# First cross attention of a decoder: row maxima taken two batches ahead, clears moved, and two small attentions written out without their copies

**Profile.** The page is one execution under the profiler, slowest core; times in us unless marked ns, Lnnn a source line. Parts: engine busy times, 40 slices in busy tenths (PEclk is TensorE's granted clock), DMA queues, the critical chain, the costliest instruction groups (busy, mean ns, idle before and its releaser), DMA issues.

```text
span 1063.9 us, 16702 instructions
## 1 busy us (share of the span) xinstructions
PE 937.6 (88%) x5558; PEld 561.1 (53%) x5558; DVE 697.7 (66%) x1083; ACT 589.8 (55%) x1165; POOL 411.9 (39%) x263
## 2 busy tenths in 40 slices
PE   6679989996699899989987888999999999998776
PEld 3335545552155444544543544777777776765444
DVE  3689879986878667777315544678668668752352
ACT  3467768763466666666844773444543453443344
POOL 2597666643101110110001110457757767665001
PEclk9899999996599989999999997799999999999998
DMA  2267677849389866696203001111100100000010
GB/s 65 96 260 269 208 254 235 308 161 162 83 177 136 112 89 104 106 131 85 43 1 109 18 16 56 29 45 41 56 28 28 56 28 0 29 1 1 4 36 24
DMA packets 51396, 98.09 MB, mean 92 GB/s; under 512 B 13937, under 2 KB 27729, under 8 KB 51202
## 3 DMA queue, kind: packets, MB, share of 16 engines
q1 hardware_dynamic: 45394, 74.24, 31.4%
q10 hardware_dynamic: 5936, 23.00, 5.9%
HBM read 78.01 MB, written 16.68 MB: 89 GB/s over the span
## 4 chain that ended last, share of the span: by engine, by line
PE 58%; DVE 7%; ACT 6%; issue 4%; POOL 2%; DMA 1%; SPq 1%; ACTq 0%; POOLq 0%; DVEq 0%
PE ps L1481 10%; PE ps L1504 10%; PE ps L885 7%; PE ps L861 7%; PE ps L831 6%; PE ps L1448 4%; PE ps L915 3%; DVE arena L1000 2%; PE ps L1213 2%; ACT arena L1315 2%; PE ps L1461 1%; POOL arena L1593 1%; DMA arena<-arena 1%; PE ps L1522 1%; DVE arena L1264 1%
## 5 line engine op out<-in xcount | busy, mean ns | idle before, releaser
L1593 POOL TENSOR_TENSOR arena<-arena 128x800 f32<-128x800 f32 x96 | 185.0, 1927 | 112.9 <-ACT arena L1565 112.1
L941 ACT ACTIVATE arena<-ps 128x400 f32<-128x400 f32 (+1 forms) x384 | 168.0, 503 | 81.5 <-PE ps L885 80.3
L980 DVE TENSOR_REDUCE arena<-ps 128x1 f32<-128x512 f32 (+3 forms) x273 | 163.2, 652 | 63.0 <-PE ps L831 58.7
L1565 ACT ACTIVATE arena<-arena 128x400 f32<-128x400 f32 x192 | 101.0, 536 | 133.4 <-DVE arena L1623 133.2
L1623 DVE TENSOR_TENSOR arena<-ps,arena 128x400 f32<-128x400 f32 x192 | 106.3, 568 | 89.0 <-PE ps L1504 88.9
L1481 PE MATMUL ps<-arena 128*128 128x400 f32 (+1 forms) x384 | 150.6, 501 | 0.4 <-issue 0.4
L885 PE MATMUL ps<-arena 97*128 97x200 bf16 (+1 forms) x768 | 122.6, 256 | 20.9 <-DMA arena<-arena 15.8
L582 POOL TENSOR_TENSOR arena<-arena 128x800 f32<-128x800 f32 x63 | 118.5, 1896 | 43.2 <-DVE arena L690 26.7
L831 PE MATMUL ps<-arena 128*128 128x512 bf16 (+3 forms) x312 | 125.1, 411 | 10.0 <-DVE arena L1000 5.2
L690 DVE TENSOR_TENSOR_SCAN arena<-ps,arena 128x400 f32<-128x400 f32 x128 | 119.6, 977 | 20.7 <-POOL arena L582 8.6
L885 PEld LDWEIGHTS ps<-arena 97*128 97x128 bf16 (+1 forms) x768 | 64.4, 99 | 83.0 <-issue 31.9
(11 more groups left out here) (210 smaller groups left out, 1342.9 us busy)
## 6 DMA issues: line engine op xcount, KB each, us to landing
arena<-b_rows SPq DMA_DIRECT2D x64, 400.0 KB, 4.9
arena<-k_parts SPq DMA_DIRECT2D x56, 361.0 KB, 11.1
k_parts<-arena ACTq DMA_DIRECT2D x8, 1083.0 KB, 6.7
v_rows<-arena ACTq DMA_DIRECT2D x8, 816.0 KB, 10.6
arena<-v_rows SPq DMA_DIRECT2D x8, 816.0 KB, 19.4
ctxT<-ctx_t ACTq DMA_DIRECT2D x8, 722.0 KB, 9.7
ctxT<-ctx_t SPq DMA_DIRECT2D x8, 722.0 KB, 4.1
arena<-ctx SPq DMA_DIRECT2D x8, 704.0 KB
```

Of the source, the lines that this page charges most:

```text
L941: nc.scalar.activation(PT[kt % 2][0:n, g * HT:(g + 1) * HT], PS[0:n, QK_BANKS[g], 0:HT], ACT.Exp).then_inc(exp_done, 1)
L980: nc.vector.tensor_reduce(MX[0:m, t, c:c + 1], PS[0:m, max_bank(unit), 0:KC[c][1]], X_AXIS, ALU.max).then_inc(mx_read, 1)
L1593: nc.gpsimd.tensor_tensor(DS[0:n, :], PT5[kt % 2][0:n, :], (ZERO if kt == 0 else DS)[0:n, :], ALU.add).then_inc(ds5, 1)
```

**Starting point.**

- time before, median of 3: 1062.86 us (1062.28 to 1063.9)
- the profiled execution's own time: 1065.72 us
- its span in the profile: 1063.9 us
- TensorE busy (PE): 937.6 us, 88%
- VectorE busy (DVE): 697.7 us, 66%
- ScalarE busy (ACT): 589.8 us, 55%
- GpSimd busy (POOL): 411.9 us, 39%
- chain that ended last, by engine: PE 58%, DVE 7%, ACT 6%, issue 4%, POOL 2%, DMA 1%
- of it, first cross attention on PE: L885 7%, L861 7%, L831 6%
- mean granted clock of TensorE: 0.941

**Task.**

```python
def _L0_xattn_ref(Q, K, V, Wq, bq, Wk, bk, Wv, bv, Wo, bo):   # NUM_HEAD 16, HEAD_DIM 8
    q = (Q @ Wq + bq) / T
    k = K @ Wk + bk
    v = V @ Wv + bv
    ...
    scores = jnp.einsum('bqhd,bkhd->bhqk', q, k)      # b 8, h 16, q 100, k 1444
    attn = jax.nn.softmax(scores, axis=-1)
    out = jnp.einsum('bhqk,bkhd->bqhd', attn, v).reshape(b, -1, D_MODEL)
    return out @ Wo + bo
...
x = _layernorm(x + _L0_attn_ref(x, ...))              # Mamba, both directions
x = _layernorm(x + _L0_xattn_ref(x, ctx_1024, ctx_1024, ...))
x = _layernorm(x + _L0_ffn_ref(x, ...))
x = _layernorm(x + _L1_attn_ref(x, ...))              # small: 16 heads on 100 positions
x = _layernorm(x + _L1_xattn_ref(x, ctx_1024, ...))   # 8 heads on 1444 positions
x = _layernorm(x + _L1_ffn_ref(x, ...))               # small: 8 heads on 100 positions
```

**Modification.**

- Eight of the 39 maxima (EARLY) are made two batches ahead: those of batch 1 before the first batch's score products, those of batch b + 2 in tiles 10 and 11 of batch b. The other 31 fill tiles 0 to 7, and M_AT goes from 10 to 8.
- The row of maxima goes with one transfer instead of two; QS has 13 x 128 columns for that.
- For the first batch (and for the first batch of the second cross attention) the ends of three scans are closed by a negated tensor_reduce straight into MXC, where a copy into MX and one more reduce stood.
- Three clears of VectorE go ahead of the layernorm before the stage and wait there for the stores of keys and values; a fourth, in PSUM, goes behind the first batch's maxima.
- The small attentions are written out for all batches, and TensorE reads queries and values where they lie; SyncE's copies are gone.

```diff
-        QS = [b16(16 * L) for _ in range(2)]
+        QS = [b16(13 * 128) for _ in range(2)]
...
-        M_AT = 10
+        M_AT = 8
...
-        MAX_BANKS, DEN_SLOT = (3, 4, 7), 6
+        EARLY = 8
+        MAX_BANKS, DEN_SLOT = (3, 4, 7), EARLY + 6
...
                 nc.tensor.wait_ge(mx_read, b * MAXU + unit + (1 if unit in (DEN_SLOT, DEN_SLOT + 1) else 0))
+                if unit == 1:
+                    nc.tensor.wait_ge(job_free, max(2 * b - 2, 1))
...
             nc.tensor.wait_ge(bo_ready, 1)
+            nc.tensor.wait_ge(mx_zero, 3)
...
+            for unit in range(EARLY):
+                pe_max(unit, 1, 1)
+
             def body(b, u, more):
-                nxt = 0
+                nxt, early = EARLY, 0
...
                         if more and nxt < MAXU:
                             pe_max(nxt, 1 - u, b + 1)
                             nxt += 1
+                        if more == 2 and kt > M_AT + 1 and early < EARLY:
+                            pe_max(early, u, b + 2)
+                            early += 1
...
             if slot == group - 1:
                 nc.vector.wait_ge(read, unit + 3)
-                nc.vector.tensor_copy(dst, run[g % 2][0:m, :, 255]).then_inc(copied, 1)
+                nc.vector.tensor_reduce(dst, run[g % 2][0:m, :, 255], X_AXIS, ALU.max, negate=True).then_inc(copied, 1)
...
+        def dve_xattn0_clears():
+            nc.vector.wait_ge(kp_st, 16 * B)
+            nc.vector.wait_ge(v_st, 16 * B)
+            nc.vector.memset(ONE_ROW[0:1, :].bitcast(F32), TWO_ONES).then_inc(one_row, 1)
+            nc.vector.memset(QS[0][0:96, :].bitcast(F32), 0.0).then_inc(qs_zero, 1)
+            nc.vector.memset(MX, 0.0).then_inc(mx_zero, 1)
+            nc.vector.memset(MXC, 0.0).then_inc(mx_zero, 1)
...
             block_queries(nc.vector, 0, 0)
-            nc.vector.memset(ONE_ROW[0:1, :].bitcast(F32), TWO_ONES).then_inc(one_row, 1)
-            nc.vector.memset(QS[0][0:96, :].bitcast(F32), 0.0).then_inc(qs_zero, 1)
-            nc.vector.memset(MX, 0.0).then_inc(mx_zero, 1)
+            for unit in range(MAXU):
+                m = tile_rows(unit)
+                dve_running(unit, FIRST_BANKS[unit % 5], m, KC[unit % 3][1], half_ready, HALVES, RUN, mx_read, unit % 3, 3, MXC[0:m, unit // 3:unit // 3 + 1], mx_copied)
+            nc.vector.wait_ge(mx_copied, TILES)
+            nc.vector.sem_inc(mxc_ready, 1)
 
             nc.vector.memset(PS[:, 5, 0:HT], 0.0).then_inc(mx_zero, 1)
...
-            for unit in range(MAXU):
-                m = tile_rows(unit)
-                dve_running(unit, FIRST_BANKS[unit % 5], m, KC[unit % 3][1], half_ready, HALVES, RUN, mx_read, unit % 3, 3, MX[0:m, unit // 3, :], mx_copied)
-            nc.vector.wait_ge(mx_copied, TILES)
-            nc.vector.tensor_reduce(MXC, MX, X_AXIS, ALU.max, negate=True).then_inc(mxc_ready, 1)
...
-                for unit in range(MAXU if more else 0):
+                for unit in range(EARLY, MAXU if more else 0):
                     dve_max(unit, b + 1)
...
+                for unit in range(EARLY if more == 2 else 0):
+                    dve_max(unit, b + 2)
+            for unit in range(EARLY):
+                dve_max(unit, 1)
...
-            nc.sync.dma_start(QS[u][96:97, 0:128 * (TILES - 1)], MB[0:TILES - 1, :]).then_inc(mrow_ld, 16)
-            nc.sync.dma_start(QS[u][96:97, 128 * (TILES - 1):16 * L], MB[TILES - 1:TILES, 0:TLAST]).then_inc(mrow_ld, 16)
+            nc.sync.dma_start(QS[u][96:97, :], MB[0:TILES, :]).then_inc(mrow_ld, 16)
...
-            def scores(b, par, r, i, qpar, qcount):
-                nc.tensor.wait_ge(s[f"qb_loaded{qpar}"], qcount)
+            def scores(b, par, r, i):
                 nc.tensor.wait_ge(s["subtracted"], q.before("subtracted") + i + 1)
                 for j in range(2):
-                    m = nc.tensor.matmul(PS[0:L, 2 * par + j, 0:HT], q.QB[qpar], q.KB[:, b, bass.ds((8 * r + 4 * j) * L, 4 * L)] if isinstance(b, int)
-                                         else q.KB_FLAT[:, bass.ds(b * (q.heads * L) + (8 * r + 4 * j) * L, 4 * L)], start=True, stop=True)
+                    at = (8 * r + 4 * j) * L
+                    m = nc.tensor.matmul(PS[0:L, 2 * par + j, 0:HT], q.QF[:, b * L:(b + 1) * L], q.KB[:, b, at:at + 4 * L], start=True, stop=True)
...
-                        m = nc.tensor.matmul(PS[32 * j:32 * j + 32, 6, c * w:(c + 1) * w], q.VB[u][0:L, at:at + 32], q.PT[par][0:L, g * w:(g + 1) * w],
+                        m = nc.tensor.matmul(PS[32 * j:32 * j + 32, 6, c * w:(c + 1) * w], q.VA_FLAT[0:L, b * 256 + at:b * 256 + at + 32], q.PT[par][0:L, g * w:(g + 1) * w],
...
         def steps_small(engine, q, body):
-            with engine.Fori(0, B // 2 - 1) as pair:
-                for u in range(2):
-                    body(pair * 2 + u, u, True)
-            body(B - 2, 0, q.R == 2)
-            body(B - 1, 1, False)
+            for b in range(B):
+                body(b, b % 2, b < B - 2 or (b == B - 2 and q.R == 2))
...
         @block.vector
         def _(dve):
             dve_mamba()
+            dve_xattn0_clears()
             dve_ln(1, X[1], x_ready)
             dve_xattn0()
```

More of the change, by code:

```diff
@@ L766, in rows @@
             return 128 if kt < KT - 1 else KLAST
-        MAX_BANKS, DEN_SLOT = (3, 4, 7), 6
+        EARLY = 8
+        MAX_BANKS, DEN_SLOT = (3, 4, 7), EARLY + 6
+        assert MAXU - EARLY <= 4 * M_AT
         def max_bank(unit):
@@ L876, in body @@
                 nc.tensor.wait_ge(qs_ld, b * QDMA + QDMA)
-                nc.tensor.wait_ge(mrow_ld, b * 32 + 32)
+                nc.tensor.wait_ge(mrow_ld, b * 16 + 16)
                 for kt in range(KT):
@@ L945, in body @@
                         nc.scalar.wait_ge(mt_mm, b + 2)
-                        nc.scalar.wait_ge(mrow_ld, b * 32 + 32)
+                        nc.scalar.wait_ge(mrow_ld, b * 16 + 16)
                         nc.scalar.activation(MB[0:TILES, :], PS[0:TILES, TURNED_BANK, 0:128], ACT.Copy).then_inc(job_free, 1)
@@ L1003, in dve_running @@
                 nc.vector.wait_ge(read, unit + 3)
-                nc.vector.tensor_copy(dst, run[g % 2][0:m, :, 255]).then_inc(copied, 1)
+                nc.vector.tensor_reduce(dst, run[g % 2][0:m, :, 255], X_AXIS, ALU.max, negate=True).then_inc(copied, 1)
         def tile_rows(unit):
             return 128 if unit // 3 < TILES - 1 else TLAST
+        def dve_xattn0_clears():
[5 more added lines that the diff above has]
+            nc.vector.memset(MXC, 0.0).then_inc(mx_zero, 1)
         def dve_xattn0():
             nc.vector.wait_ge(ld["l0x"], 16)
+            nc.vector.wait_ge(mx_zero, 2)
             for j in range(2):
@@ L1022, in dve_xattn0 @@
             nc.vector.tensor_scalar(BO2, PS[:, 6, 0:1], wts["l0_bo"][:, 0:1], None, ALU.add).then_inc(bo_ready, 1)
-            nc.vector.wait_ge(mx_zero, 2)
-            for unit in range(MAXU):
-                m = tile_rows(unit)
-                dve_running(unit, FIRST_BANKS[unit % 5], m, KC[unit % 3][1], half_ready, HALVES, RUN, mx_read, unit % 3, 3, MX[0:m, unit // 3, :], mx_copied)
-            nc.vector.wait_ge(mx_copied, TILES)
-            nc.vector.tensor_reduce(MXC, MX, X_AXIS, ALU.max, negate=True).then_inc(mxc_ready, 1)
             def accumulated(b):
@@ L1035, in body @@
             def body(b, u, more):
-                for unit in range(MAXU if more else 0):
+                for unit in range(EARLY, MAXU if more else 0):
                     dve_max(unit, b + 1)
-                    if b > 0 and unit == 3:
+                    if b > 0 and unit == EARLY + 3:
                         accumulated(b - 1)
@@ L1050, in sp_queries @@
                     r0 = 16 * t + 8 * s
-                    nc.sync.dma_start(dst[r0:r0 + 8, :].rearrange("d (p s q) -> d p s q", p=8, s=2)[:, :, s, :],
+                    nc.sync.dma_start(dst[r0:r0 + 8, 0:16 * L].rearrange("d (p s q) -> d p s q", p=8, s=2)[:, :, s, :],
                                       a["q_parts"][pq].rearrange("(p s d) n -> s d p n", s=2, d=8)[s][:, :, bass.ds(b * L, L)]).then_inc(done, 16)
@@ L1138, in build @@
         SMALL_SEMS = {s: sem("small_" + s) for s in (
-            "qk_mm", "v_mm", "q_ready", "k_ready", "va_zero", "va_one", "v_ready", "kb_dve", "kb_act", "qb_loaded0", "qb_loaded1",
-            "vb_loaded0", "vb_loaded1", "s_mm", "max_ready", "subtracted", "exp_done", "t_mm", "pt_ready", "pv_done", "as_ready",
+            "qk_mm", "v_mm", "q_ready", "k_ready", "va_zero", "va_one", "v_ready", "kb_dve", "kb_act", "s_mm", "max_ready", "subtracted", "exp_done", "t_mm", "pt_ready", "pv_done", "as_ready",
             "den_mm", "ln_done", "rd_ready", "acc_ready")}
@@ L1152, in __init__ @@
                 self.VA = f32(B * 256).rearrange("p (b g n) -> p b g n", b=B, g=8)
-                self.QB = [f32(L) for _ in range(2)]
-                self.VB = [f32(256) for _ in range(2)]
                 self.SS = [f32(8 * L) for _ in range(2)]
@@ L1175, in before @@
```

(38 more changed lines are left out.)

**Outcome.** Change in run time: -1.0%.

The changed kernel takes 1053.91 us (median of 6 executions, 1049.29 to 1058.77), the kernel before 1063.61 us (median of 6). The ratio on record is 0.9895, 95% interval 0.9869 to 0.9921 (the two medians by themselves give 0.991): about 1% faster, less than half of the 24 us forecast, and outside the range of 1030 to 1050 us. Further down, two of the twelve executions of the kernel with the small loops put back lie over 1.5% above its fastest; they count as slow and are left out there.

What follows compares the result with a forecast made beforehand. TensorE was taken to bound the first cross attention once its batches run, VectorE's scans before that; 12.6 + 5.8 + 0.3 + 5.5 = 24.2 us saved gave 1038.7 us, predicted as 1039, range 1030 to 1050 us.

Steps and rivals of the forecast that it cites:

- The wait for the row of maxima: At each batch's start in the first cross attention: closing maxima two tiles earlier saves all 12.6 us in seven waits.
- The eight maxima ahead of the first batch: Before the first batch: eight rough products cost perhaps 1 us more, given back by the seventh batch having eight fewer.
- The copies held up by GpSimd: First batch's maxima: GpSimd holds up two VectorE copies, 3.67 and 2.48 us; a reduce instead saves 5.8 us.
- The small attentions: Stalls at the start and around the loop, 6.1 us issue and 5.5 before the value product; half counted, 5.5 us.
- The clears: VectorE's clears leave the chain but wait for late stores ahead of the layernorm; net gain 0.3 us.

**Why the prediction was wrong.**

**The main cause of the measured time.** Of the roughly 10 us gained, 5 to 6 come from closing the first batch's scans by a reduce: with the copy put back alone the kernel took 1059.1 us instead of 1053.9 (ratio to the kernel before 0.9952, interval 0.9927 to 0.9977, against 0.9895, 0.9869 to 0.9921), and from first to last scan 28.95 us instead of 23.60. Another 4 to 7 come from two things that work on the same wait, the row of maxima sent by one transfer and the maxima made early: with both undone the kernel took 1058.2 us (0.9959, 0.9932 to 0.9987). The single transfer without early maxima gives all of it, 1052.9 us (0.9884, 0.9852 to 0.9917). The early maxima without the single transfer give nothing clear of the noise, 1057.6 us (0.9935, 0.9908 to 0.9962), and beside it nothing. They were the largest term of the forecast. The written-out small attentions gave nothing that shows either: with the loops put back alone, 1053.4 us (0.9929, 0.9895 to 0.9963, which overlaps with the changed kernel's interval).

**The wait for the row of maxima, forecast to give 12.6 us: this step failed.** The forecast took the whole wait at the batch's start as saved by an earlier close of the maxima. The wait did go: from the start of a batch's last score product to that of the next one's first it is 0.41 us instead of about 2. But part of this was given back, and part was not there to be gained. First, and most of all, the maxima made two batches ahead need that batch's rough keys in tile 10 of the 12 (counted from 0), a transfer that the forecast did not look at. SyncE issues it only behind the next batch's queries, whose twelve issues took 14.3 to 20.8 us in the first six batches. In the second batch they ended at 334.06 us of the trace; the keys landed at 341.57, and TensorE, idle for 1.36 us, went on at 341.84. Tile 10 took 5.9 us more over six batches than its undisturbed 2.5 us each, in the trace with the small loops put back 10.5. With the keys loaded a batch earlier tile 10 took 2.53 us in every batch, and the kernel 1049.6 us; the trace shows the wait gone, while the ratios, 0.9866 (0.9821 to 0.9911) and 0.9895 (0.9869 to 0.9921), are not apart. Second, even undisturbed the last five tiles and the batch's start fell only from 12.99 us (2.47, 2.44, 2.78, 1.81, 3.49) to 11.67 (2.77, 1.71, 1.60, 2.52, 3.07): 1.3 us, not 1.8. The gap itself fell by 1.56 us, and the same eleven rough products took 0.24 us more in their new tiles.

The single transfer, which the forecast did not price, takes 0.7 us of the 2 us at each start when it stands without early maxima. Both remedies aim at one wait, and their gains do not add. With their keys loaded earlier they were 3.3 us ahead of the kernel without them between the medians (1049.6 against 1052.9 us), with overlapping intervals, so whether they pay once the keys are there in time stays open.

**The eight maxima ahead of the first batch, forecast at 1 us lost and given back.** This held roughly: from the last scan to the first score product it took 5.70 us instead of 4.59 (4.09 with the single transfer and no early maxima, so the eight cost 1.6), and the seventh batch, with eight maxima fewer, took 28.6 us instead of 31.5 (30.8 in that same kernel without early maxima).

**The copies held up by GpSimd, forecast at 5.8 us: the mechanism was right, the size a little off.** The two traces show 4.2 us less from first to last scan, and 5.35 us was measured with the copy put back. The forecast took a long copy less a short one as lost, 3.5 and 2.3 us. In the kernel before, the first lost only 1.9: the next scans began beside it, at 257.31, and the scans after them at 261.09, 3.78 us later where 1.87 is the pitch. The SBUF page of the Trainium skill (SBUF — State Buffer, section "Who interferes with whom") says that a copy can take both of VectorE's port pairs, one of them shared with GpSimd, that whoever comes second to the shared pair is fully blocked, and that a tensor_reduce never contends on this chip. The trace agrees: the copies put back ended 0.03 and 0.02 us after GpSimd's instructions, after 4.78 and 2.48 us, and none of the 20 reduces took over 0.159 us.

**The small attentions, forecast at 5.5 us: this step failed.** It took half of two waits of TensorE to go with the loop and the copies (half of 6.1 and 5.5 is 5.8; it wrote 5.5), with fetch stalls in the written-out code as the reason for halving, which no run here shows. The 6.1 us called "issue" have nothing to do with either. One of its two halves in the kernel before, ahead of the first transposes of the second small attention:

```profile
1013.35 0.99 DVE L1279 TENSOR_REDUCE arena<-ps 100x8 f32<-100x800 f32 x1 [0.50 <-PE ps L1205]
1014.38 0.99 DVE L1285 TENSOR_TENSOR arena<-ps,arena 100x800 f32<-100x800 f32 x1
1015.40 0.87 ACT L1315 ACTIVATE arena<-arena 100x800 f32<-100x800 f32 x1 [3.90 <-DVE arena L1285]
1016.37 1.32 PE L1213 MATMUL ps<-weights_mamba,arena 100*100 100x100 f32 x8 [3.06 <-issue]
```

In these 3.06 us VectorE takes the maximum of the first scores and subtracts it, and ScalarE takes the exponential that TensorE then turns: a chain that the change leaves as it is. In the written-out code the same product waits 3.21 us, now put down to ScalarE's exponential, which ended 0.1 us ahead of the product before and 0.25 us after. The other wait, 5.5 us by ScalarE and 1.5 us by "issue" before, is 7.0 us by ScalarE with the copies gone. Both stages took the same, within the spread of the traces, in either form: 71.0 to 71.5 us written out and 71.3 and 72.0 in the loop, 43.9 to 45.3 and 44.6 and 45.6.

**The clears, forecast at 0.3 us net.** From the query product to the first scan it took 6.96 us instead of 7.57. Seven traces that share the moved clears have 5.69 to 7.20 us there, so a gain of this size can't be told from the spread.

What stays open: the changed kernel's trace was 7 us better against that of before than the medians are, and this was not taken apart. The wait for rough keys was at its lowest in that trace, 5.9 us of up to 10.5. In the trace of before TensorE's granted clock was 0.50, the lower of its levels (1.2 GHz), from 385.2 to 392.0 us, beginning in an idle gap of 2.24 us, and the fourth batch's first tile took 4.50 us there instead of 2.44. And delays of all kinds stand in every trace outside the start of a batch and tile 10: tiles 0 to 9 of the second to the seventh batch took 6.1 to 12.5 us more in all than the shortest of the same tile, 9.4 in the kernel before and 10.7 in the changed one. The forecast did not look at them, and they were not tested.

**What to carry to other kernels.**

When work is moved earlier, list what that work itself reads and when its transfers are issued: here the early products' own operand sat behind twelve issues of 14 us and more in the same queue. Count a wait once: two remedies for the same wait do not add, and here, with that operand late, the cheap one (one transfer instead of two) was worth as much as both. A wait without a releaser in a profile is an unknown, not yet a stall that the new code form removes: look at what the other engines do meanwhile.

**What the runs showed of the hardware.**

A copy of three elements per partition, 0.16 to 0.17 us by itself, took 4.78 us beside three GpSimd instructions in a row (1.60, 0.79 and 2.86 us), while a reduce of the same elements beside the same product took 0.16.

A second small transfer, issued right behind the first, made the row 0.6 us later each time: the gap at the batch's start was 1.83 to 1.91 us in six of seven batches with two and 1.25 to 1.29 with one.

The time to issue goes with how busy the queue is: in the changed kernel SyncE's twelve issues of a batch's queries took 14.3 to 20.8 us right behind the loads of a batch's keys and values, with the DMA engines busy throughout (share 1.04 to 1.06 in the first two of these stretches), and 4.1 us for the first batch, with no such load issued in the 20 us before it and a share of 0.20:

```profile
271.07 4.12 SPq L1072 DMA_DIRECT2D arena<-q_parts  x12
```

Executions of one kernel on one chip spread by up to 15 us, and the granted clock of TensorE goes with it: with the small attentions in their loops, one execution took 1046.56 us at a mean granted clock of 0.951, another 1061.78 at 0.940. Which of the two makes the other is not shown. A single trace against a single trace can mislead by more than this change was worth.
